# A graph layer and an expert transformer block on one core: work of the second norm, the router's exponential, the feed-forward weights and the last norm's root put in other places

**Trace summary.** The page is one execution under the profiler, slowest core; times in us unless marked ns, Lnnn a source line. Parts: engine busy times, 40 slices in busy tenths (PEclk is TensorE's granted clock), DMA queues, the critical chain, the costliest instruction groups (busy, mean ns, idle before and its releaser), DMA issues.

```text
span 1570.8 us, 37693 instructions
## 1 busy us (share of the span) xinstructions
PE 1454.6 (93%) x15322; PEld 900.8 (57%) x15322; DVE 1091.3 (69%) x1634; ACT 801.4 (51%) x1099; POOL 404.5 (26%) x233
## 2 busy tenths in 40 slices
PE   5899898799999999899999989999999998699998
PEld 4877566454656556454555555446566565355665
DVE  8899856466888987453777849569898875556200
ACT  4388733223887878312577751247878783421000
POOL 0210132340212122530011243511212126395100
PEclk9999999799999999999999999999999998899999
DMA  5000221310000000110000000310000001402000
GB/s 125 1 2 2 54 72 53 103 58 1 2 3 2 3 3 2 55 61 1 1 3 3 2 28 27 92 35 3 2 2 3 2 2 54 119 0 81 13 26 26
DMA packets 12669, 44.22 MB, mean 28 GB/s; under 512 B 3740, under 2 KB 3990, under 8 KB 9205
## 3 DMA queue, kind: packets, MB, share of 16 engines
q1 hardware_dynamic: 11207, 39.47, 8.3%
q10 hardware_dynamic: 1308, 2.56, 0.7%
HBM read 34.35 MB, written 7.68 MB: 27 GB/s over the span
## 4 chain that ended last, share of the span: by engine, by line
PE 72%; DVE 14%; issue 7%; ACT 5%; POOL 1%; DVEq 1%; DMA 0%; ACTq 0%; POOLq 0%
PE PS L758 20%; PE PS L897 8%; PE PS L914 8%; PE PS L792 7%; PE PS L773 5%; PE PS L973 4%; PE PS L804 4%; PE PS L734 3%; DVE arena L1583 3%; PE PS L977 3%; PE PS L975 3%; ACT arena L1222 2%; PE PS L899 2%; DVE arena L1573 1%; DVE arena L1444 1%
## 5 line engine op out<-in xcount | busy, mean ns | idle before, releaser
L1583 DVE TENSOR_REDUCE arena<-PS 128x2 f32<-128x1024 f32 (+7 forms) x316 | 313.1, 997 | 32.6 <-PE PS L914 25.2
L758 PE MATMUL PS<-arena 128*128 128x512 f16 (+1 forms) x1728 | 316.0, 345 | 15.0 <-DVE arena L1544 8.9
L1213 ACT ACTIVATE arena<-PS 128x1024 f32<-128x1024 f32 (+4 forms) x324 | 266.4, 822 | 113.0 <-PE PS L899 82.4
L588 POOL TENSOR_TENSOR arena<-arena 128x708 f16<-128x708 f32 (+9 forms) x81 | 136.3, 1683 | 680.0 <-ACT arena L1222 680.0
L1573 DVE TENSOR_TENSOR arena<-arena 128x708 f16<-128x708 f32 (+7 forms) x243 | 239.6, 986 | 61.7 <-ACT arena L1222 59.0
L1222 ACT ACTIVATE arena<-arena 128x1024 f16<-128x1024 f32 (+4 forms) x324 | 275.4, 851 | 0.0
L758 PEld LDWEIGHTS PS<-arena 128*128 x1728 | 170.5, 99 | 160.2 <-issue 25.9
L973 PEld LDWEIGHTS PS<-arena 128*128 128x128 f16 (+1 forms) x2040 | 183.3, 97 | 122.0 <-issue 90.5
L973 PE MATMUL PS<-arena 128*128 128x65 f16 (+1 forms) x2040 | 220.6, 195 | 24.9 <-DVE arena L1618 13.8
L897 PE MATMUL PS<-arena 64*128 64x354 f16 (+8 forms) x1944 | 218.3, 330 | 2.3 <-ACT arena L1230 2.1
L975 PE MATMUL PS<-arena 128*128 128x64 f16 (+1 forms) x2040 | 218.2, 192 | 0.0
(11 more groups left out here) (216 smaller groups left out, 1729.6 us busy)
## 6 DMA issues: line engine op xcount, KB each, us to landing
arena<-x_spill SPq DMA_DIRECT2D x2, 2240.0 KB
arena<-in_tm_w SPq DMA_DIRECT2D x4, 1024.0 KB, 4.8
arena<-in_up_w SPq DMA_DIRECT2D x4, 1024.0 KB, 4.9
arena<-in_dn_w SPq DMA_DIRECT2D x4, 1024.0 KB, 4.8
x_spill<-arena SPq DMA_DIRECT2D x4, 896.0 KB
arena<-in_cr_w SPq DMA_DIRECT2D x3, 1024.0 KB, 4.8
out<-arena SPq DMA_DIRECT2D x10, 250.0 KB
arena<-in_x ACTq DMA_DIRECT2D x2, 1120.0 KB
```

The lines of the kernel that those rows point to most:

```text
L758: last = mm_(PS[:, b * ACC + s:b * ACC + e], w[:, k, ds(m * 128, 128)], v[:, k, s:e], start=(k == 0 and i == 0), stop=(k == KD - 1 and i = ...
L1213: a_(e32[u % 3][0:rows_, :, 0:e - s], PS[0:rows_, at:at + 1024].rearrange("p (h c) -> p h c", h=2)[:, :, 0:e - s], ACT.Exp).then_inc(S["ex ...
L1583: v.tensor_reduce(part_max[g % 2][0:rows_, :, t - CHUNKS[c][0], r], PS[0:rows_, at0:at0 + 1024].rearrange("p (h c) -> p h c", h=2)[:, :, 0 ...
```

**Old kernel.**

| what | value |
|---|---|
| time, median of 3 runs | 1574.2 us (1573.83 to 1574.44) |
| profiled execution, its own time | 1572.61 us |
| profiled execution, span of the trace | 1570.8 us |
| TensorE busy | 1454.6 us, 93% of the span |
| VectorE busy | 1091.3 us, 69% |
| ScalarE busy | 801.4 us, 51% |
| GpSimd busy | 404.5 us, 26% |
| mean granted TensorE clock | 0.978 of full speed |
| chain that ended last, by engine | PE 72%, DVE 14%, issue 7%, ACT 5%, POOL 1% |

**Computes.**

```python
x = x + gnn(layernorm(x))                       # adjacency product, 512x512 linear
y = layernorm(x)
pooled = y.mean(axis=1)
h = gelu(pooled @ router_w1.T + router_b1)
route = softmax(h @ router_w2.T + router_b2)    # 2 x 4 experts
idx_s, idx_t = argmax(route[:, :4]), argmax(route[:, 4:])
xn = ln(y, norm_s_w, norm_s_b)                  # first norm
spatial_out = attention(xn, spatial weights[idx_s])
xt = ln(y, norm_t_w, norm_t_b)                  # second norm
temporal_out = xt + causal_attention(xt, temporal weights[idx_t])
fused = cross_attention(spatial_out, temporal_out)
y = y + fused
h2 = ln(y, norm_mlp_w, norm_mlp_b)              # last norm
y = y + gelu(h2 @ mlp_w1.T + mlp_b1) @ mlp_w2.T + mlp_b2
return x + y
```

**Change tried.**

- Second norm: its high halves (VectorE) and low halves (GpSimd) are no longer made batch by batch behind each turned block, but in four whole blocks of 1250 columns: the high halves behind the first weights, the low halves behind the split of the first value weights. The waits on `xt_low` count 4 in place of 12 and stand later.
- Router: ScalarE takes the exponential directly behind Gelu; the block of the last batch that stood between them follows it.
- FFN weights: GpSimd splits the first three FFN matrices ahead of its units of the cross attention, and the load of the last bias row no longer waits for the cross attention's value tiles.
- Last norm: the high halves of the middle batch go from ScalarE to VectorE. The last batch's root stands behind the first block of the middle batch, and its normalised sums behind the second; before, both stood behind all four blocks.

```diff
...
             sp.dma_start(x2[0:FULL], x0_d[0:FULL]).then_inc(x0_in, 16)
             sp.dma_start(x2[FULL:TP], x0_d[FULL:TP]).then_inc(x0_in, 16)
             load(CRO, A["cr_ow"])
-            sp.wait_ge(accT_free, TBASE["CRO"] + 2)
             sp.dma_start(bb[1][:, :], A["dn_b"].broadcast_to([128, D])).then_inc(rows_in["DN"], 16)
             for j in range(4):
                 load(UP0 + j, A["up_w"][j])
...
                 pool.wait_ge(xr_in[i], 32)
                 for t in range(s, e):
                     g.tensor_tensor(xb[:, t, :], xb[:, t, :], bb[0][0:TP, :], ALU.add).then_inc(xb_ready, 1)
-            for i, (s, e) in enumerate(BATCHES):
-                for m in range(KD):
-                    pool.wait_ge(xt_high, KD * i + m + 1)
-                    at = slice(TP * s, TP * e)
-                    g.tensor_tensor(xt[1][:, m, at], xt32[m][:, at], xt[0][:, m, at], ALU.subtract).then_inc(xt_low, 1)
             pool.sem_inc(w_split, 1)
             split(SPQ)
             pool.wait_ge(spilled, 192)
...
             link(g.memset(v_one[:, :, :, HD:HD + 2], 1.0))
             pool.sem_inc(rows_zeroed, 1)
             split(SPV)
+            for m in range(KD):
+                pool.wait_ge(xt_high, m + 1)
+                g.tensor_tensor(xt[1][:, m, :], xt32[m], xt[0][:, m, :], ALU.subtract).then_inc(xt_low, 1)
             pool.wait_ge(accT_done, TBASE["SPV"])
             split(SPO)
             attention(0)
...
                 last = g.tensor_tensor(x2[:, t, :], x2[:, t, :], bb[0][0:TP, :], ALU.add)
             link(last)
             pool.sem_inc(x0b_ready, 1)
-            attention(2)
             pool.wait_ge(accF_done, FBASE["CRQ"] + 4)
             split(UP0)
             pool.wait_ge(accF_done, FBASE["CRK"] + 4)
             split(UP0 + 1)
             pool.wait_ge(accT_done, TBASE["CRV"] + NT)
             split(UP0 + 2)
+            attention(2)
             pool.wait_ge(accT_done, TBASE["CRO"] + NT)
             pool.wait_ge(zT_dve, 24)
             split(UP0 + 3)
...
             attention(0, False, "SPV", SPV, xn, FB["SPQ"] + 4 + 2)
             pe.wait_ge(att[0]["oT_taken"], GROUPS)
             feature_product("SPO", SPO, at_)
-            pe.wait_ge(xt_low, 3 * KD)
+            pe.wait_ge(xt_low, KD)
             feature_product("TMK", TMK, xt)
             feature_product("TMQ", TMQ, xt)
             attention(1, True, "TMV", TMV, xt, FB["TMQ"] + 4 + 2)
...
                 for t in range(s, e):
                     a_(x0[:, t, :], x1[:, t, :], ACT.Identity, scale=rstd2[:, 0, t:t + 1], bias=nmr[:, t:t + 1]).then_inc(x0_ready, 1)
 
-            def first_features(i, blocks=range(KD)):
+            def first_features(i):
                 s, e = BATCHES[i]
                 at = slice(TP * s, TP * e)
-                for m in blocks:
+                for m in range(KD):
                     act.wait_ge(zT_done, KD * i + m + 1)
                     for dst, weight in ((xs32[m], 0), (xt32[m], 2)):
                         last = a_(dst[:, at], PS[:, TURN_BANKS[m]:TURN_BANKS[m] + TP * (e - s)], ACT.Identity,
...
             a_(idle, zero_col[0:1, :], ACT.Gelu)
             act.wait_ge(r_hid, 1)
             a_(hid[:, :], PS[:, O_BANK:O_BANK + 1], ACT.Gelu, bias=rb1[:, :]).then_inc(r_gelu, 1)
-            first_features(2, range(1))
             act.wait_ge(r_max, 1)
             a_(rt[0:1, 1, :], rt[0:1, 0, :], ACT.Exp, bias=rt[0:1, 2, 0:1], accum_out=rt[0:1, 2, 1:2]).then_inc(r_exp, 1)
-            first_features(2, range(1, KD))
+            first_features(2)
 
             act.sem_inc(accF_read, 2)
 
...
                 s, e = BATCHES[i]
                 root(rstd[:, s:e], rstd[:, s:e])
                 act.wait_ge(nmr_ready, i + 4)
-                for t in range(s, e):
+                normal_sums(i)
+
+            def normal_sums(i):
+                for t in range(*BATCHES[i]):
                     if t != Z2_DVE:
                         a_(z2[:, t, :], x2[:, t, :], ACT.Identity, scale=rstd[:, t:t + 1], bias=nmr[:, t:t + 1]).then_inc(z2_act, 1)
 
-            def last_features(i):
+            def last_features(i, blocks=range(KD)):
                 s, e = BATCHES[i]
-                for m in range(KD):
+                for m in blocks:
                     act.wait_ge(zT_done, 12 + KD * i + m + 1)
-                    for dst in (xs32[m], h2[0][:, m, :])[0:2 if i else 1]:
+                    for dst in (xs32[m], h2[0][:, m, :])[0:2 if i == 2 else 1]:
                         last = a_(dst[:, TP * s:TP * e], PS[:, TURN_BANKS[m]:TURN_BANKS[m] + TP * (e - s)], ACT.Identity,
                                   scale=norms[:, 4, m:m + 1], bias=norms[:, 5, m:m + 1])
                     last.then_inc(zT_act, 1)
...
             read_features("CRQ", q_b[:, 2, :], scale=0.125 / WS)
             read_features("CRK", cr_b[:, 1, :])
             attention(2)
-            for i in range(3):
-                last_norm(i)
-                last_features(i)
+            last_norm(0)
+            last_features(0)
+            last_norm(1)
+            last_features(1, range(1))
+            root(rstd[:, 8:NT], rstd[:, 8:NT])
+            last_features(1, range(1, 2))
+            act.wait_ge(nmr_ready, 6)
+            normal_sums(2)
+            last_features(1, range(2, KD))
+            last_features(2)
             act.wait_ge(zT_dve, 24)
             for j in range(4):
                 read_features(f"UP{j}", up_b[:, 4 * j:4 * j + 4], fn=ACT.Gelu)
...
                 dve.wait_ge(zT_act, KD * i + m + 1)
                 link(v.tensor_copy(xn[0][:, m, at], xs32[m][:, at]))
                 v.tensor_tensor(xn[1][:, m, at], xs32[m][:, at], xn[0][:, m, at], ALU.subtract).then_inc(zT_dve, 1)
-                v.tensor_copy(xt[0][:, m, at], xt32[m][:, at]).then_inc(xt_high, 1)
 
             for j in range(3):
                 low_part(j)
...
                 first_weights(k)
             dve.wait_ge(keys_split, KD)
             dve.sem_inc(w_taken, 1)
+            for m in range(KD):
+                v.tensor_copy(xt[0][:, m, :], xt32[m]).then_inc(xt_high, 1)
 
             dve.wait_ge(spb_in, 32)
             dve.wait_ge(tmb_in, 16)
...
 
             dve.wait_ge(spilled, 192)
             split_features("SPK", k2)
-            dve.wait_ge(xt_low, 3 * KD)
             split_features("SPQ", q2)
             dve.wait_ge(rows_zeroed, 1)
             attention(0)
+            dve.wait_ge(xt_low, KD)
             split_features("SPO", so)
             split_features("TMK", k2)
             split_features("TMQ", q2)
...
                 s, e = BATCHES[i]
                 at = slice(TP * s, TP * e)
                 dve.wait_ge(zT_act, 12 + KD * i + m + 1)
-                if i == 0:
+                if i < 2:
                     link(v.tensor_copy(h2[0][:, m, at], xs32[m][:, at]))
                 v.tensor_tensor(h2[1][:, m, at], xs32[m][:, at], h2[0][:, m, at], ALU.subtract).then_inc(zT_dve, 1)
```

**Predicted.** The prediction took TensorE to wait for the small engines in three stretches, most in the last norm, where VectorE carries the chain. Its sum, 9 + 2 - 3.5 = 7.5 us less, gave 1566.8 us, range 1562.5 to 1571.5.

**After the run.** Change in run time: -0.32%.

The changed kernel took 1568.92 us, median of 6 runs (1566.76 to 1574.28), against 1574.56 us for the kernel before (median of 6, 1573.83 to 1575.52): 0.9968 of the time, 95% interval 0.9956 to 0.998. It is faster by 5.6 us.

A forecast was written before the change was run, and what follows sets the result against it.

The forecast's parts named there:

- Last norm: In the last norm, VectorE freed from GpSimd's FFN splits and an earlier last root together give 9 us.
- freeing VectorE: In the last norm, FFN splits gone ahead of the cross attention give VectorE back about 6.8 us.
- The last root: In the last norm, the root put between blocks, less four casts VectorE takes over, gives 2.2 us.
- Router and first weights: Table load runs during VectorE's maximum, and the second norm's four casts leave VectorE's path to first weights: 2 us won.
- Opening of the cross attention: GpSimd's first unit comes late and the third split holds VectorE's first low halves: 3.5 us lost.
- GpSimd coming late to its first unit: At the cross attention's opening, the third split ends near 1058, so the first unit is late by 1 to 3 us.
- the casts that left VectorE's path: The second norm's four casts of 0.28 leave VectorE's path to the first weights, within the 2 us counted there.

The follow-up runs named there:

- second trace: The changed kernel run again with no edit, for another trace; 1569.53 us, median of 12 runs, 0.9972 of the kernel before.

**Why the prediction was right in sum, and which steps missed.**

The forecast was 7.5 us less; measured were 5.6 us in the first timing and 4.8 us in the second, inside the stated range. The direction and the main gain were right; two of the losses were larger than forecast, and 2.1 us that the forecast had not counted, won at a higher clock, made up for part of them. That part of the agreement is luck. Stretches are told by two traces of the changed kernel (spans of 1572.5 and 1566.5 us, 1570.8 before) and by variants of it, as the lateness of the same matmul against the kernel before.

- **Last norm, forecast 9 us less.** In both traces of the changed kernel it won 10.4 us, and this is the main cause of the faster kernel. GpSimd's FFN splits had held VectorE's casts (4.28 us in place of 0.42); with the splits gone from there each ran at its short duration, and TensorE came 5.6 us sooner to the turn of the middle batch. The same 5.6 us showed with one split put back, which ends before VectorE's chain begins, and with the second norm put back; with all three splits put back behind the cross attention 0.8 us were lost there. So freeing VectorE is worth 5.6 to 6.4 us, forecast as 6.8. The last root, between the blocks, gave 2.8 us in all five traces, forecast as 2.2 (its idle time of 3.49 less four casts of 0.41 would be 1.9). The other 2.1 us were won ahead of VectorE's chain, where TensorE waited as long as before: its granted clock from 1302 to 1330 was 0.94 there, 0.82 before, and 0.88 in the three variants, which won 0.6 to 0.9 us. The forecast had not counted this.
- **Router and first weights, forecast 2 us less.** The two traces of the changed kernel give 1.7 and 2.0. The exponential's table load runs while VectorE finds the maximum, and VectorE began the split of the first weights at 288.75 us in place of 289.98. Ahead of that it stood 1.57 us for the load of those weights, for which it had not waited before, so the load bounds this gain. With the second norm put back, which leaves the router's part, 1.0 us was won.
- **Opening of the cross attention, forecast 3.5 us more: mis-sized.** It lost 8.7 and 7.1 us. The forecast laid up to 3 us of it on GpSimd coming late to its first unit; in both traces GpSimd sat idle for 3.22 us ahead of that unit. What happened is that VectorE was held three times (in the second trace 3.16, 1.74 and 3.95 us for operations of 0.2, 1.2 and 1.2) by the second and third split. TensorE, which has no slack there, waited 4.5 and 4.0 us longer than before and fell to its lower clock (0.86 and 0.91 from 1040 to 1076, before 1.00), which made up most of the other 4.2 and 3.1 us. In the kernel with the second norm put back the clock stayed at 1.00, TensorE waited 3.2 us longer and the same place lost 3.8 us; GpSimd did come to its unit straight from the third split there, but all but 0.1 us of the loss was made before that unit ended. So the forecast's size came near that of the waits, though by another path than it gave, and the fall of the clock was left out. With only the third split put behind the cross attention the loss was 0.6 us and the kernel took 1566.54 us.
- **Opening of the spatial attention: a term that was missing.** GpSimd's low halves of the second norm, now four operations in 13.37 us, stand beside VectorE's split of the queries, whose operations took 3.16 and 3.58 us in place of 0.81 and 1.46. TensorE waited 2.20 us for it in the first trace and 1.82 in the second, and 3.9 and 2.4 us were lost since the first weights. The size varies: the variants with the third split or all splits put back have the same second norm, and lost 0.4 and 1.6 us there. With the second norm put back batch by batch nothing was lost there, and the kernel took 1567.22 us. The forecast counted the casts that left VectorE's path, and not where the other half of that work went.

For the second trace the balance is: 2.0 us won at the first weights, 2.4 lost at the spatial attention's opening, 1.5 won back on the way, 7.1 lost at the cross attention's opening, 10.4 won in the last norm, 0.2 late at the start: 4.4 us less, the difference of the spans (1570.8 and 1566.5) but for rounding.

The holding itself is told by the Trainium skill, page "SBUF — State Buffer", section "Who interferes with whom": a cast or scaling of VectorE in one of its two-port modes contends with GpSimd, a VectorE instruction with two inputs in SBUF contends with a GpSimd instruction that reads SBUF, and the one that issues second blocks until the first is done. The trace agrees with that rule: in the second trace the held cast ended at 1045.15 and GpSimd's row at 1045.10, while a reduction from PSUM kept its 1.21 us. The same page of the Trainium skill says that the order of issue decides who stands; here the last operation of GpSimd's third split took 4.92 us in place of 4.06 where it started beside a VectorE operation under way.

What stays open: why the clock falls in one execution and not in another. With the third split early three traces show losses of 3.8, 7.1 and 8.7 us at the cross attention's opening, and the executions of the changed kernel spread from 1565.67 to 1576.01 us. No variant undid the router's order or the root's place alone, so their shares rest on the traces.

**What to carry to other kernels.**

Work that is moved off one stage to GpSimd's free time is not free where it lands: look at what VectorE does on SBUF in the new stretch, and count one GpSimd operation's remaining time for each VectorE operation that meets it. A good place for such a split is a stretch in which VectorE has little to do on SBUF, like the 9 us between the last unit of the cross attention and the last norm's chain, where one split cost nothing. VectorE's reductions from PSUM were not held either (1.21 us beside a GpSimd row), though no run placed a split by that alone. A short wait of TensorE can cost more than itself, since its clock may fall behind it (here 4.0 us of added waits came with a loss of 7.1); a sum of durations leaves that out.

**What the runs showed of the hardware.**

Two engines with back-to-back work on SBUF take turns: beside GpSimd's four subtractions (13.37 us) every VectorE operation that began in that time was drawn out to 3.2 or 3.6 us, about one GpSimd operation (13.37 us for four) each. The changed kernel's executions spread over 10 us (1565.67 to 1576.01), those of the kernel before over 4 (1572.59 to 1576.43); with the second norm put back it was 2 in five executions (1566.63 to 1568.55). The table load of ScalarE ran ahead of the wait for its input, 1.28 us in all, with the exponential 0.02 us behind it.
